# Gate scores taken while the rows are normalized, a normalization merged into the graph layer, and four stage seams rearranged

### What does this kernel compute?

```python
xn = _layernorm(x)
x = x + gnn0(xn, edge_index) + mix0(xn[None])[0]
# experts of layer 0: each expert takes its 312 best nodes
xn = _layernorm(x)
probs = softmax(einsum('BTC,CE->BTE', xn, gate_w))            # gate scores, 8 experts
top_p, top_idx = top_k(transpose(probs, (0, 2, 1)), cap)
y = gelu(xn[top_idx] @ w1) @ w2 * top_p                       # added at top_idx
x = x + scattered(y)
# layer 1
xn = _layernorm(x)
h = relu(xn @ W_self0 + mean_of_neighbours(xn) @ W_neigh0 + b0)
out = h @ W_self1 + mean_of_neighbours(h) @ W_neigh1 + b1
# linear attention: a quotient for each element of the output
attn = numerator / denominator                                # then attn @ w_o
x = x + out + attn @ w_o
# experts of layer 1: a node goes to one expert
logits = _layernorm(x) @ Wg
```

### What does the change do?

It has these parts.

- Gate scores (`Logits`): for each tile of rows, 24 matmuls with the rows as the stationary side and 8 gate columns moving, issued inside norm1 and inside the last slab of sage1, behind the transposes. The score products, copies and transposes of choose and assign go.
- norm2 goes; sage0 loads, normalizes and transposes tile by tile and takes each tile's z product of slab 0 right behind it. The split of slab 1's weights moves behind the last z.
- The last slab's quotients of both attentions: the numerators and denominators stay on chip, the vector engine divides in the output phase between the remainders of parts 2, 3 and 5. In layer 1 four parts are loaded before the phase ends.
- choose: lists of experts 0 and 1 first, in a bank of their own; their rows are gathered while the other six lists are made.
- block: its two buffers are emptied, its first weights loaded and the slots read inside assign.
- sage1: the last slab's transposes use three banks where they had four, as the fourth holds the scores; `out` shares the tile `own`, with a wait for the store.

```diff
+                if gate is not None:
+                    gate.load(sp)
...
+                    if gate is not None:
+                        gate.vector(dve)
...
+                    if gate is not None:
+                        gate.keep(dve, gates)
                 else:
...
+                if gate is not None:
+                    gate.scalar(act)
...
-                if normalize:
+                if gate is not None:
+                    for i in range(T // 2 + 1):
+                        if i < T // 2:
+                            pair(i)
+                        for t in range(2 * i - 2, 2 * i) if i else ():
+                            pe.wait_ge(s_lo, t + 3)
+                            gate.tensor(pe, t, gates, act_hi, act_lo)
...
-                for j, (o, n) in enumerate(CHUNKS):
-                    sp.wait_ge(s_num, NC * (SLABS - 1) + j + 1)
-                    sp.dma_start(mixt[(SLABS - 1) * P:, o:o + n], num[:, j, 0:n]).then_inc(s_st[j], 16)
                 for j in range(NC):
-                    sp.wait_ge(s_st[j], 16 * SLABS)
+                    sp.wait_ge(s_st[j], 16 * (SLABS - 1))
+                output.load_parts(sp, mixt)
...
                     elif kind == "n":
-                        n = CHUNKS[j][1]
+                        o, n = CHUNKS[j]
+                        if g == SLABS - 1:
+                            dve.wait_ge(s_n, NC * g + j + 1)
+                            dve.tensor_copy(output.last[:, o:o + n], bank[bank_of((g, "n", j))][:, 0:n]).then_inc(s_num, 1)
+                            return
                         dve.wait_ge(s_less, NC * g + j + 1)
-                        dve.reciprocal(num[:, j, 0:n], num[:, j, 0:n]).then_inc(s_rec, 1)
...
+                    elif kind == "n" and g < SLABS - 1:
+                        o, n = CHUNKS[j]
                         dve.wait_ge(s_rec, NC * g + j + 1)
-                        dve.tensor_tensor(num[:, j, 0:n], bank[bank_of((g, "n", j))][:, 0:n], num[:, j, 0:n], ALU.mult) \
+                        dve.tensor_tensor(num[:, o:o + n], bank[bank_of((g, "n", j))][:, 0:n], num[:, o:o + n], ALU.mult) \
                            .then_inc(s_num, 1)
...
+QUOTIENT_AFTER = (2, 3, 5)
...
+    def load_parts(self, sp, mixt):
+        for k in range(self.ahead):
+            sp.dma_start(self.parts[k][:, :], mixt[k * P:(k + 1) * P, :]).then_inc(self.s_parts[k], 16)
...
+        def whole_part(k):
+            return part[k % DEEP][:, :] if k < KD - 1 else output.last
...
-                for k in range(KD):
+                for k in range(output.ahead, KD - 1):
                     if k >= DEEP:
                         sp.wait_ge(s_plo, k - DEEP + 1)
-                    sp.dma_start(part[:, k % DEEP, :], mixt[k * P:(k + 1) * P, :]).then_inc(s_part[k % DEEP], 16)
...
+                def quotient(j):
+                    o, n = CHUNKS[j]
+                    dve.reciprocal(output.below[:, o:o + n], output.below[:, o:o + n]).then_inc(s_rec, 1)
+                    dve.wait_ge(s_rec, j + 1)
+                    dve.tensor_tensor(output.last[:, o:o + n], output.last[:, o:o + n], output.below[:, o:o + n], ALU.mult) \
+                       .then_inc(s_quot, 1)
...
-                    dve.tensor_tensor(act_lo[:, k, :], part[:, k % DEEP, :], act_hi[:, k, :].bitcast(F32),
+                    dve.tensor_tensor(act_lo[:, k, :], whole_part(k), act_hi[:, k, :].bitcast(F32),
                                       ALU.subtract).then_inc(s_plo, 1)
+                    if k in QUOTIENT_AFTER:
+                        quotient(QUOTIENT_AFTER.index(k))
...
-                    act.wait_ge(s_part[k % DEEP], 16 * (k // DEEP + 1))
-                    act.activation(act_hi[:, k, :], part[:, k % DEEP, :], ACT.Copy).then_inc(s_phi, 1)
+                    if k < KD - 1:
+                        act.wait_ge(s_part[k % DEEP], 16 * (k // DEEP + 1))
+                    else:
+                        act.wait_ge(s_quot, NC)
+                    act.activation(act_hi[:, k, :], whole_part(k), ACT.Copy).then_inc(s_phi, 1)
...
+class Logits:
...
+    def load(self, sp):
+        sp.dma_start(self.gate[:, :, :], self.gate_w.rearrange("(k p) e -> p k e", p=P)).then_inc(self.s_in, 16)
+    def scalar(self, act):
+        act.wait_ge(self.s_in, 16)
+        act.activation(self.parts[0][:, :, :], self.gate[:, :, :], ACT.Copy).then_inc(self.s_hi, 1)
+    def vector(self, dve):
+        dve.wait_ge(self.s_hi, 1)
+        dve.tensor_tensor(self.parts[1][:, :, :], self.gate[:, :, :], self.parts[0][:, :, :].bitcast(F32), ALU.subtract) \
+           .then_inc(self.s_lo, 1)
+    def tensor(self, pe, t, bank, act_hi, act_lo):
+        if t == 0:
+            pe.wait_ge(self.s_lo, 1)
+        rows = slice(t * R, (t + 1) * R)
+        for k in range(KD):
+            ins = mm3(pe, bank[0:R, t * E_N:(t + 1) * E_N], (act_hi[:, k, rows], act_lo[:, k, rows]),
+                      [x[:, k, :] for x in self.parts], k == 0, k == KD - 1)
+        ins.then_inc(self.s_mm, 1)
+    def keep(self, dve, bank):
+        dve.wait_ge(self.s_mm, T)
+        dve.tensor_copy(self.prob[:, :, :], bank[0:R, 0:T * E_N].rearrange("p (t e) -> p t e", e=E_N)).then_inc(self.s_kept, 1)
+        dve.wait_ge(self.s_kept, 1)
...
-    def tensor(pe, act_hi, act_lo):
-        pe.wait_ge(s_glo, 1)
-        for j, (o, n) in enumerate(CHUNKS):
-            for k in range(KD):
-                for x in (act_hi, act_lo):
-                    ins = pe.matmul(wide_ps[:, j, 0:n], parts[:, k, :, :].rearrange("p s e -> p (s e)"), x[:, k, o:o + n],
-                                    start=k == 0 and x is act_hi, stop=k == KD - 1 and x is act_lo)
-            ins.then_inc(s_mm, 1)
-        pe.wait_ge(s_score, NC)
-        for t in range(T):
-            ins = pe.transpose(ps[:, t, :], score[:, t * R:(t + 1) * R], ident[0:2 * E_N, 0:2 * E_N])
-        ins.then_inc(s_turned, 1)
...
-        dve.wait_ge(s_ghi, 1)
-        dve.tensor_tensor(parts[:, :, 1, :], gate[:, :, :], parts[:, :, 0, :].bitcast(F32), ALU.subtract).then_inc(s_glo, 1)
-        dve.wait_ge(s_turned, 1)
-        link(dve.tensor_reduce(prob[:, :, :], ps[:, :, :].rearrange("p t (s e) -> p t e s", s=2), AX.X, ALU.add))
...
+                pool.wait_ge(s_take, 1)
+                for e in range(2):
+                    fetch.gather(pool, e)
...
-                with pe.Fori(0, E_N) as e:
+                def lists(out, e):
...
+                every = [x[:, :, :, :].rearrange("p j e c -> p (j e c)") for x in (pc_first, pc)]
+                for x in every:
+                    pe.matmul(x, nil[:, 0:CAPR], nil[:, :], start=True, stop=False)
+                for e in range(2):
+                    lists(pc_first, e)
+                pe.matmul(every[0], nil[:, 0:CAPR], nil[:, :], start=False, stop=True).then_inc(s_first, 1)
+                with pe.Fori(2, E_N) as e:
+                    lists(pc, e)
+                pe.matmul(every[1], nil[:, 0:CAPR], nil[:, :], start=False, stop=True).then_inc(s_list, 1)
...
-                dve.wait_ge(s_list, 1)
-                link(dve.tensor_copy(said[:, :, :, :], pc[:, :, :, :]))
-                dve.scalar_tensor_tensor(chosen[:, :, :], said[:, :, :, 0], float(R), said[:, :, :, 1], ALU.mult, ALU.add)
-                link(dve.tensor_tensor(share[:, :, :], said[:, :, :, 2], said[:, :, :, 3], ALU.add))
-                dve.tensor_tensor(share[:, :, :], share[:, :, :], said[:, :, :, 4], ALU.add).then_inc(s_got, 1)
...
+                def told_of(out, experts, made, done):
+                    dve.wait_ge(made, 1)
+                    link(dve.tensor_copy(said[:, :, experts, :], out[:, :, experts, :]))
+                    dve.scalar_tensor_tensor(chosen[:, :, experts], said[:, :, experts, 0], float(R), said[:, :, experts, 1],
+                                             ALU.mult, ALU.add).then_inc(done, 1)
+                    link(dve.tensor_tensor(share[:, :, experts], said[:, :, experts, 2], said[:, :, experts, 3], ALU.add))
+                    dve.tensor_tensor(share[:, :, experts], share[:, :, experts], said[:, :, experts, 4], ALU.add) \
+                       .then_inc(s_got, 1)
+                hots(0)
+                told_of(pc_first, slice(0, 2), s_first, s_take)
+                with dve.Fori(1, E_N // 2) as i:
+                    hots(i)
+                told_of(pc, slice(2, E_N), s_list, s_told)
+                dve.wait_ge(s_told, 1)
+                dve.wait_ge(s_got, 2)
...
-                for e in range(2):
-                    gather(e)
...
+                if gate is not None:
+                    gate.load(sp)
+                if new is not None:
+                    for t in range(2):
+                        new.load(sp, t)
+                    slabs.load(sp)
+                    for t in range(2, Normed.XS):
+                        new.load(sp, t)
...
+                    if new is not None and k + Normed.XS < T:
+                        new.load(sp, k + Normed.XS)
```

(169 more changed lines are left out.)

174 lines of the change are left out of this document (81 added, 93 removed).

### Where does the old version spend its time?

The page is one execution under the profiler, slowest core; times in us unless marked ns, Lnnn a source line. Parts: engine busy times, 40 slices in busy tenths (PEclk is TensorE's granted clock), DMA queues, the critical chain, the costliest instruction groups (busy, mean ns, idle before and its releaser), DMA issues. The chain is left out here.

```text
span 3358.4 us, 51908 instructions
## 1 busy us (share of the span) xinstructions
PE 2737.8 (82%) x19156; PEld 2552.4 (76%) x19156; DVE 1634.2 (49%) x3162; ACT 965.4 (29%) x1925; POOL 776.1 (23%) x779
## 2 busy tenths in 40 slices
PE   4676677688878788558996799989999799998368
PEld 3544477687878778547885799989999789998257
DVE  6265545465566288555554322234544432226445
ACT  3254432222222056304452200023433211101033
POOL 0255556544544122102221000000000001001154
PEclk7787788788998889767998899999999899999589
DMA  9642232222227498426774411121110564124073
GB/s 228 172 129 67 67 106 82 72 80 75 77 64 216 106 228 213 139 75 162 207 195 97 120 43 42 31 63 36 54 46 29 156 177 124 57 65 128 1 251 134
DMA packets 224457, 370.52 MB, mean 110 GB/s; under 512 B 38776, under 2 KB 166136, under 8 KB 222991
## 3 DMA queue, kind: packets, MB, share of 16 engines
q1 hardware_dynamic: 187809, 286.61, 30.0%
q0 software_dynamic: 36432, 80.98, 9.4%
HBM read 279.39 MB, written 99.46 MB: 113 GB/s over the span
## 5 line engine op out<-in xcount | busy, mean ns | idle before, releaser
L314 PE MATMUL mix_bank<-mix_wkv_lo,layer_act_hi 128*125 128x256 f32 x1280 | 364.8, 285 | 20.3 <-issue 19.8
L313 PE MATMUL mix_bank<-mix_wkv_hi,layer_act_hi 128*125 128x256 f32 x1280 | 366.8, 287 | 13.6 <-issue 13.4
L315 PE MATMUL mix_bank<-mix_wkv_hi,layer_act_lo 128*125 128x256 f32 x1280 | 364.9, 285 | 15.1 <-issue 14.7
L521 POOL DMA_INDIRECT edge_gl<-xl,edge_idx x168 | 173.3, 1031 | 401.1 <-DVE edge_e L587 227.5
L313 PEld LDWEIGHTS mix_bank<-mix_wkv_hi,layer_act_hi 128*125 128x125 f32 x1280 | 242.9, 190 | 22.6 <-issue 21.4
L315 PEld LDWEIGHTS mix_bank<-mix_wkv_hi,layer_act_lo 128*125 128x125 f32 x1280 | 242.8, 190 | 20.3 <-issue 20.3
L314 PEld LDWEIGHTS mix_bank<-mix_wkv_lo,layer_act_hi 128*125 128x125 f32 x1280 | 243.0, 190 | 17.0 <-issue 16.5
L840 PE MATMUL count_pa<-count_hot_s,count_hot_d 125*125 125x416 bf16 (+1 forms) x624 | 161.5, 430 | 75.5 <-DVE count_hot_s L754 54.5
L528 POOL DMA_INDIRECT scores<-edge_e,edge_idx x168 | 174.7, 1040 | 134.9 <-DMA scores<-edge_e,edge_idx 92.7
L840 PEld LDWEIGHTS count_pa<-count_hot_s,count_hot_d 125*125 125x125 bf16 x624 | 105.7, 175 | 131.7 <-DVE count_hot_s L754 66.8
L313 PE MATMUL out_bank<-out_w_hi,layer_act_hi 128*125 128x256 f32 x640 | 186.0, 291 | 10.9 <-DVE layer_act_lo L1699 8.8
(11 more groups left out here) (522 smaller groups left out, 7533.6 us busy)
## 6 DMA issues: line engine op xcount, KB each, us to landing
ffn_raw<-in_L_ffn_w_dram SPq DMA_DIRECT2D x16, 2048.0 KB
scores<-targets_hole SPq DMA_DIRECT2D x40, 546.9 KB
gat_sc<-scores SPq DMA_DIRECT2D x10, 2187.5 KB
block_raw<-in_L_ffn_W_dram SPq DMA_DIRECT2D x16, 1024.0 KB
mix_raw<-in_L_mix_w_qkv_dram SPq DMA_DIRECT2D x24, 512.0 KB
sage_cnt<-at SPq DMA_DIRECT2D x20, 546.9 KB
out_part<-mixt SPq DMA_DIRECT2D x16, 625.0 KB
norm_x<-x SPq DMA_DIRECT2D x20, 448.0 KB
```

What stands on the lines that cost most here:

```text
L313: pe.matmul(out, lhs[0], rhs[0], start=first, stop=False)
L314: pe.matmul(out, lhs[0], rhs[1], start=False, stop=False)
L315: return pe.matmul(out, lhs[1], rhs[0], start=False, stop=last)
L521: pool.indirect_dma_start(buf[:, slot, j, :], None, x, self.at(row, EB * b + j)).then_inc(self.s_g[slot], 16)
```

### How fast was the old version?

| what | us |
|---|---|
| median of 3 runs (lowest to highest) | 3351.54 (3334.91 to 3352.23) |
| the profiled execution's own time; its span | 3360.09; 3358.4 |
| PE, DVE, ACT, POOL busy in the span | 2737.8, 1634.2, 965.4, 776.1 |
| mean granted clock of TensorE | 0.883 |
| norm1's last remainder ends; softmax of choose begins | 1442.8; 1459.6 |
| lists of choose done; first transpose of expert; first product | 1526.5; 1537.5; 1543.0 |
| norm2: first statistics; its last transposes; last z of slab 0 | 1827.0; 1868.1; about 1905 |
| mix1: last matmul; last quotient ends; first product of out1 | 2611.8; 2619.8; 2629.9 |
| sage1's last slab with normalization: begin, end of its remainders | 3035; 3100.6 |
| softmax of assign begins | 3118.5 |
| slots written from; rows of block gathered from; its first transpose | 3175.5; 3203.4; 3208.7 |

### What was expected?

The prediction saw the change act at seams where the tensor engine waits, and in sage1's last slab, which has no room. Gains of 55 and 11 less 19 and 5 gave 42 us: 3310 us, range 3288 to 3332.

### Faster or slower?

About level: a run takes 0.41% more time than it did.

| | before | after |
|---|---|---|
| median, us (lowest to highest; runs) | 3350.13 (3329.84 to 3373.16; 42) | 3365.67 (3335.05 to 3391.69; 42) |
| the profiled execution's own time; its span | 3360.09; 3358.4 | 3374.73; 3372.9 |
| mean granted clock of TensorE | 0.883 | 0.877 |

The ratio of after to before is 1.0041, 95% interval 1.0026 to 1.0057. The kernel became 0.4% slower, 14 us by the ratio, where 42 us of gain had been forecast.

The account below looks back on a forecast made before the run.

Parts of the forecast that it names:

- 55 in the seams: Where the tensor engine waits, and in the merged sage0: gains in choose, expert, sage0, both attentions' ends and block, summing to 55 us.
- the price of a score matmul: norm1 and sage1: eight-column matmuls start 0.107 us apart, paced by their weight loads.
- twice the price at the low clock: Strongest way to the other side: scores take twice 0.107 us, norm1 grows 25, sage1 30, sage0 gains nothing; about 3357 us.
- not faster: Whole kernel: within 0.5% given chance 0.06, slower 0.02.
- sage1's last slab: Tensor engine busy 61.37 of 66 us; 24 scores for each of nine tiles add 23, less idle 4: plus 19 us.
- norm1 and the seam to choose: Seam of 16.8 us keeps last tiles' scores and a barrier, saving 9; norm1 grows 5 at the lower clock.
- The first two lists and their gathers: choose into expert: rows gathered early let expert's first product start some 4 us earlier.
- The merged normalization: norm2 merged into sage0: vector engine sets the pace at about 5.3 us a tile, slab 1's split follows; saves 16 us.
- Quotients kept on chip: Ends of both attentions: out1's first product comes 10 us earlier, quotients hide behind its products; out0 gains 8.
- assign's seam: What follows the last slab in assign shrinks from 17.9 to about 7 us: minus 11.
- block's start: block: the 7 us of memsets ahead of the first gather go, a gain of 8 us.

### Why was the prediction wrong?

The main cause of the measured outcome is the new way of making the gate scores: 24 matmuls of eight moving columns for each tile, placed in norm1 and in sage1's last slab. With the old way of scoring alone put back, and all else of the change kept, the kernel took 3330.45 us, ratio 0.9927 (0.9902 to 0.9951) to the kernel before; with the new one the ratio is 1.0041 (1.0026 to 1.0057). The scores in the stages thus cost 1.1%, some 38 us, and eat the 0.7% that the rest gains. The old way needed 48 matmuls with 416 or 418 moving columns for the scores of a layer, 10.5 us from the first to the end of the last; the new way needs 240, which at 0.109 to 0.21 us each are 26 to 50 us. Whether the same 240 would have cost less in a phase of their own, or the 48 wide ones more inside the stages, no run shows. The forecast was a net gain of 42 us, from 55 in the seams and 11 in assign less 19 in sage1 and 5 in norm1.

- **The step that failed: the price of a score matmul and the clock at which it runs.** The forecast took 0.107 us, read where the clock was high, and counted only the matmuls' own time. In norm1 they took up to 0.21 us each, and in sage1 the clock fell behind them for the large matmuls. The forecast named twice the price at the low clock as the way to about 3357 us, with 25 more in norm1, 30 more in sage1 and nothing gained in the merged sage0, and gave all of "not faster" 8%. For norm1 this is what came; the profile before already showed norm1 at a clock of 0.60, so the doubled price was the one to calculate with there. For sage1 some 30 us came for another reason than the one it gave, and sage0 did gain. That the measured 3365.67 us lies near this case's 3357 is thus in part luck.
- **sage1's last slab: +19 forecast, +29.3 measured.** The own time was right (24 x 0.109 = 2.6 us a tile), though for eight tiles and not the nine of the forecast, and so was that hardly any idle time would take it up. The slab's two other changes, three banks for its transposes and the wait for the store, cost nothing that shows: with the old scores and both still in it, it took 64.1 us from its last z (the product with the neighbour weights) to its last remainder, as before. The missing term is the clock: in each tile the granted clock falls from 1.00 to 0.50 behind the run of small matmuls, and the large ones slow from 0.12 to 0.21 us each for some 3.3 us. A tile grew from 6.0 to 10.2 us. With the same score matmuls issued singly between the large ones the clock stayed at 1.00 and the tile took 8.68 us: the clock is 1.5 us a tile, some 12 us over eight tiles.
- **norm1 and the seam to choose: a net gain of 4 forecast (9 less 5), a loss of 15.1 measured, and of 25 in two other profiles of the same code.** The forecast had 5.1 us for the 48 score matmuls of a pair of tiles. At 0.21 us each they took 10 us, beside 3.2 of transposes; that exceeds the 8.0 us in which VectorE does a pair, and the pair took 13.3. So it was throughout in the two other profiles. In the profile of after the clock rose during three pairs' transposes and fell again within their scores, and such a pair took 10.2. The tail was hardly cut: from the end of the last remainder to the softmax 17.2 us became 15.7, since two tiles' scores and the backlog run at a clock of 0.51 behind it. And VectorE lost 9.80 us at the start, as ScalarE waited in order for gate weights requested behind six tiles of rows. With these requested first the wait was 0.27 us, but TensorE then held the stage at clock 0.50, and the whole kernel showed no gain (ratio 1.0054, 1.0021 to 1.0088, to before).
- **The first two lists and their gathers: 4 forecast as gain, a loss of 2.7 measured.** Making all lists in one loop again, and gathering afterwards, was 2.5 us shorter in the profile (37.4 against 39.9 us). What the early rows save in the next stage (12.9 to 9.6 us) is lost in the longer list stage (25.0 to 30.3).
- **The merged normalization: 16 forecast, 12.4 measured.** The mechanism was right: a tile's statistics came every 4.99 us, and the forecast had 5.3 by VectorE. The forecast named a split of weights behind the last z, as slab 1's. In the kernel it is the split of the first slab's own weights, which the very next products read: TensorE waits 4.92 us for it.
- **Quotients kept on chip: in layer 1 10 forecast, 10.7 measured.** For layer 0, 8 were forecast; by norm1's first statistics 2.7 are visible, but in the five profiles of kernels with this change, which are alike up to there, that point lies between 1377.3 and 1405.0 us, so this term is neither confirmed nor refuted.
- **assign's seam (last remainder to softmax): 11 forecast, 7.7 measured.** The last two tiles' scores stand behind the last remainder, at a clock of 0.50, and VectorE waits 8.59 us for them.
- **block's start: 8 forecast, 3.7 measured.** From the last slot written to the first gather 13.3 us became 6.8. But from assign's softmax to its last slot 70.1 us became 73.8: a cast there takes 3.88 us in place of 0.22 while the two memsets, now inside assign, run. The timeline of the kernel after, VectorE and then GpSimd (start us, us, engine, line, operation):

```profile
3137.90 2.45 DVE L1879 SCALAR_TENSOR_TENSOR assign_poly<-assign_poly,assign_rest 125x80 f32<-125x80 f32 x9
...
3141.34 3.88 DVE L1962 CAST assign_under<-assign_under_f 125x125 bf16<-125x125 f32 x1
3141.70 3.52 DVE L2043 TENSOR_TENSOR assign_reach<-ffn_prob,assign_trial 125x224 bf16<-125x224 f32 x2
```

```profile
3138.19 3.50 POOL L3000 MEMSET ffn_rows<- 128x4096 f32 x1
3141.64 3.50 POOL L3000 MEMSET ffn_keep<- 128x4096 f32 x1
```

  and the same two of the kernel before, with no memset beside them:

```profile
3124.55 0.22 DVE L1913 CAST assign_under<-assign_under_f 125x125 bf16<-125x125 f32 x1
3124.91 0.81 DVE L1994 TENSOR_TENSOR assign_reach<-assign_prob,assign_trial 125x224 bf16<-125x224 f32 x2
```

  The cast ends at 3145.22, just behind the second memset's end at 3145.14, and the comparison, which follows on the same engine, ends with it. No run took the memsets away, so this is read from times that coincide.

### What carries over to other kernels?

Price a group of small matmuls at the clock that the stage will have, and price what they do to the clock for the matmuls behind them: norm1, at a clock of 0.60 before, had no room for matmuls that took 0.21 us there, and sage1, at 0.98, lost its clock behind them. Count the matmuls of both ways first: with the few columns stationary (here the gate) 48 did what took 240 with the rows stationary, and the kernel with the 48, in a phase of their own, was the fastest of those measured. Where the rows must be stationary, spreading the small matmuls among large ones kept the clock at 1.00 and the slab 10.8 us shorter (82.6 against 93.4 us), though the whole kernel wasn't measurably faster for it. A load that an engine waits for in order belongs ahead of the bulk loads (9.80 us of waiting became 0.27), even if here another limit took the gain. And look at what a fill that is moved off the critical path will run beside.

### What did the runs show of the hardware?

- A matmul of 128x125 stationary and eight moving columns starts 0.109 us behind its neighbour at clock 1.00 and 0.21 us at 0.50, so its price doubles at the low level although hardly anything moves through the array. The Trainium skill, "TensorE: Matmul & The Clock Gate", section "LDWEIGHTS (loading the stationary operand)", gives the load of a stationary operand as its columns divided by 1.2 in ns; for 125 columns that is an estimate of 104 ns. The distance at clock 1.00 agrees with it; the section names no clock, and the 0.21 us at 0.50 is not what it gives.
- TensorE can be busy without a gap (3.50 of 3.50 us, 1.50 of 1.50) and still be granted the low clock. In sage1 the fall came behind 24 matmuls with eight moving columns in a row, and in norm1 inside a row of 48; the same 24 alternating with ones of 256 columns kept 1.00. The skill's page just named, section "What's actually happening", has the clock set by how busy the array has been; the busy share of the profile alone would not have foretold this fall, as it is full on both sides of it.
- While GpSimd fills a buffer (3.50 us), nine operations of VectorE with both inputs in SBUF took 2.45 us, as without it, but a cast grew from 0.22 to 3.88 us. No run took the fill away; the times coincide. The Trainium skill, "SBUF — State Buffer", section "Who interferes with whom", says that a VectorE instruction with two inputs in SBUF is not held up by a GpSimd instruction that only writes, while a cast can be; the trace agrees with both.
